# A two-layer mixture-of-experts kernel: inversion sums, first loads and the first mixes of the last stage at other places in the engines' orders

### Which function is being tuned?

```python
def _L0_cond_ref(x, t_emb, router_W, router_bias, w1, w3, w2, W1e, W2e):
    shared = silu(xf @ w1) * (xf @ w3) @ w2
    s = sigmoid(concatenate([xf, tf], -1) @ router_W)
    _, topk_idx = top_k(s + router_bias, 2)          # gates: chosen s, normalised
    h = gelu(einsum('nc,ech->enh', xf, W1e))
    routed = einsum('ne,enc->nc', combine, einsum('enh,ehc->enc', h, W2e))
    return (shared + routed) / 3
def _L0_ffn_ref(x, Wr, br, W1, b1, W2, b2):
    top_p, top_i = top_k(softmax(x @ Wr + br), 2)
    y = relu(x @ W1[e] + b1[e]) @ W2[e] + b2[e]      # for the chosen experts
    return sum of the chosen y, weighted with top_p
def _L1_cond_ref(Efou, y, weight):
    w = weight * y / 16, each row divided by its norm
    return einsum('boi,bil->bol', w, Efou reshaped)  # the "mix"
def _L1_ffn_ref(x, W1, b1, W2, b2):
    return relu(x @ quantise(W1).T + b1) @ quantise(W2).T + b2
x = x + _L0_ffn_ref(_L0_cond_ref(x, cond_1024, ...), ...)
x = x + _L1_ffn_ref(_L1_cond_ref(x, cond_1024, ...), ...)
```

### Which lines change?

- The first group of x is loaded ahead of everything else, and all eight groups ahead of the shared ffn's first weights (`w13`); these are split into high and low parts after all of x. The square root and reciprocal of the mix's norms move from the first groups of x into the expert tiles.
- In the first shared ffn, the downs of group 0 stand after ups 5 and 6 (before: 4 and 5), of group 1 after 9 and 10 (before: 8 and 9). The eight inversion sums stand after ups 6, 7, 8, 8, 8, 9, 10, 10 (before: 7, 7, 8, 8, 9, 9, 10, 10).
- In the beats, the last of the four inversion sums of a half stands one beat earlier, and tile 16 is combined with the second half and no longer in a gap of the first.
- Steps 0 to 2 of the last loop, with `mix(0)` to `mix(2)` and what goes with them on the other engines, stand beside the ffn steps 73, 75 and 77 (of 0 to 80); the preparation of the first five token tiles begins two steps earlier. `zf`, `zT_hi`, `zT_lo` get a place of their own.

```diff
+        down_after = {5: (0, 0), 6: (0, 2), 9: (1, 0), 10: (1, 2)}
+        invert_after = (6, 7, 8, 8, 8, 9, 10, 10)
...
-        combine_beat[HT + 3] = HT
-        combine_beat.update({SHARED_BEATS - 2 + i * 4 // 3: HT + 1 + i for i in range(HT - 1)})
+        combine_beat.update({SHARED_BEATS - 2 + i * 4 // 3: HT + i for i in range(HT)})
...
-        invert_beat = [[b + 6, b + 7, b + 7, b + 8] for b in shift_beat]
+        onehot_beat = [[b + 5, b + 6, b + 6, b + 7] for b in shift_beat]
+        invert_beat = [[b + 6, b + 7, b + 7, b + 7] for b in shift_beat]
...
-        prep_step = {FT + 16 + 4 * t: t for t in range(AHEAD)}
+        prep_step = {FT + 14 + 4 * t: t for t in range(AHEAD)}
+
+        FIRST = 3
+        lead_step = {HALVES * FT - 5 + 2 * i: i for i in range(FIRST)}
...
-                for g in range(3):
+                load_x(0)
+                sp.dma_start(rW_f, rW).then_inc(rw_in, 16)
...
+                for g in range(2, NG):
                     load_x(g)
                 sp.dma_start(w13_f, w13).then_inc(w13_in, 16)
-                for g in range(3, NG):
-                    load_x(g)
                 sp.dma_start(w2_f, w2).then_inc(w2_in, 16)
...
-                        if 7 <= n < 11:
-                            invert_cond(2 * (n - 7))
-                            invert_cond(2 * (n - 7) + 1)
-                        if g and j < 2:
+                        for i in range(2 * HT // BATCH_COLS * 2):
+                            if invert_after[i] == n:
+                                invert_cond(i)
+                        if n in down_after:
                             pe.wait_ge(shw_lo, 2)
-                            shared_down(g - 1, 2 * j)
-                            shared_down(g - 1, 2 * j + 1)
+                            shared_down(*down_after[n], 0)
+                            shared_down(*down_after[n], 1)
...
                     if 0 <= s - 3 < HALVES * FT:
                         down(CT + s - 3)
+                    if s in lead_step:
+                        mix(lead_step[s])
                     route_pe(SHARED_BEATS + s)
...
-                for s in range(NT + 5):
+                for s in range(FIRST, NT + 5):
                     if 0 <= s - 3 < NT:
                         e_up_pe(s - 3)
...
-                    if g == 3:
-                        act.wait_ge(w13_in, 16)
-                        nc.scalar.activation(f2(w13_hi), w13_f, ACT.Copy).then_inc(shw_hi, 1)
+                act.wait_ge(w13_in, 16)
+                nc.scalar.activation(f2(w13_hi), w13_f, ACT.Copy).then_inc(shw_hi, 1)
...
+                    if s == 28:
+                        act.wait_ge(nrm_sum, 1)
+                        nc.scalar.activation(nrm[:], nrm[:], ACT.Sqrt).then_inc(root_done, 1)
...
+                    if s in lead_step:
+                        last_step(lead_step[s])
+
+
+                for s in range(FIRST, NT + 6):
+                    last_step(s)
```

More of the change, by code:

```diff
@@ L174, in program @@
         ob = take([P, RING // 2, D], F)
+        zf = take([P, 2, KC, P], F)
+        zT_hi, zT_lo = take([P, 2, KC, PAIR], H), take([P, 2, KC, PAIR], H)
         take = room(spare[:])
@@ L188, in program @@
         take = room(W1f[:].rearrange("p a e n -> p (a e n)"))
-        zf = take([P, 2, KC, P], F)
-        zT_hi, zT_lo = take([P, 2, KC, PAIR], H), take([P, 2, KC, PAIR], H)
         hf = take([P, 2, CH, PAIR], F)
@@ L275, in _ @@
             def _(sp):
[L277 to L280, removed]
                 def load_x(g):
@@ L285, in load_x @@
                     sp.dma_start(xstage[:, g % XS], xT[:, g]).then_inc(xT_in[g % XS], 16)
-                for g in range(3):
+                load_x(0)
+                sp.dma_start(rW_f, rW).then_inc(rw_in, 16)
+                sp.dma_start(rWc_sb, rWc).then_inc(rw_in, 16)
+                sp.dma_start(condT, cond).then_inc(rw_in, 16)
+                load_x(1)
+                sp.dma_start(cf[:], constf).then_inc(consts_in, 16)
+                for g in range(2, NG):
                     load_x(g)
                 sp.dma_start(w13_f, w13).then_inc(w13_in, 16)
-                for g in range(3, NG):
-                    load_x(g)
                 sp.dma_start(w2_f, w2).then_inc(w2_in, 16)
-                sp.wait_ge(nrm_done, 1)
-                sp.dma_start(norm_d, nrm[:]).then_inc(nrm_out, 16)
                 for e in range(E):
@@ L324, in _ @@
                         load_weights(LS + T // 4)
+                    if T == 36:
+                        sp.wait_ge(nrm_done, 1)
+                        sp.dma_start(norm_d, nrm[:]).then_inc(nrm_out, 16)
                     store_y(T)
@@ L359, in to_mix, with last_dma @@
                                          xm_tok[bb * SEQ:(bb + 1) * SEQ, t % RING, qh]).then_inc(xm_in[t % XM], 16)
+                def last_dma(s):
+                    t = s + AHEAD
+                    if t + 3 < NT:
+                        load_xr(t + 3)
+                    if t - 1 < NT:
+                        to_mix(t - 1)
                 for s in range(HALVES * FT + 3):
@@ L386, in _ @@
                             to_mix(t - 1)
+                    if s in lead_step:
+                        last_dma(lead_step[s])
                     if s >= 3:
                         store_y(CT + s - 3)
[L391 to L397, removed]
+                for s in range(FIRST, NT + 8):
+                    last_dma(s)
                     if s >= 7 and s - 7 < NT:
@@ L488, in _ @@
                         gather_z(prep_step[s + 4])
+                    if s - 1 in prep_step and prep_step[s - 1] >= AHEAD - 2:
+                        gather_z(prep_step[s - 1] + 2)
                     if s in prep_step:
@@ L491, in _ @@
                         mod_lo(prep_step[s])
-                for s in range(-2, NT):
-                    if AHEAD <= s + AHEAD + 2 < NT and s + 2 >= 0:
+                for s in range(NT):
+                    if s + AHEAD + 2 < NT:
                         gather_z(s + AHEAD + 2)
-                    if 0 <= s and s + AHEAD < NT:
+                    if s + AHEAD < NT:
                         add_c2(s + AHEAD)
@@ L570, in shared_up, with shared_down @@
                     last.then_inc(sh_up, 1)
-                def shared_down(g, u):
+                def shared_down(g, u, more=0):
+                    u += more
                     m = g * GT + u
@@ L764, in _ @@
                         pose_x(CT)
[L767 to L781, removed]
                 def mix(t):
@@ L799, in mix @@
                     last.then_inc(e_mix, 1)
+                for s in range(HALVES * FT + 3):
+                    if 0 < s < HALVES * FT:
+                        pose_x(CT + s)
+                    if 0 <= s - 1 < HALVES * FT:
+                        up(CT + s - 1)
+                    if 0 <= s - 2 < HALVES * FT:
+                        pose_h(CT + s - 2)
+                    if 0 <= s - 3 < HALVES * FT:
+                        down(CT + s - 3)
+                    if s in lead_step:
+                        mix(lead_step[s])
+                    route_pe(SHARED_BEATS + s)
+                    combine_pe(SHARED_BEATS + s)
+                    if s == FT + 4:
+                        pe.wait_ge(ones_done, 1)
+                        pe.wait_ge(abs_done, 2)
+                        MM(bank[7][:, 0:2], onesf[:], asum[:], start=True, stop=True).then_inc(sum_done, 1)
                 def e_up_pe(t):
@@ L880, in _ @@
                 x_high(1)
-                act.wait_ge(nrm_sum, 1)
-                nc.scalar.activation(nrm[:], nrm[:], ACT.Sqrt).then_inc(root_done, 1)
                 for g in range(2, NG):
@@ L923, in _ @@
                     shared_high(n)
-                    if n % SC < 2 and n >= SC:
-                        for u in range(2):
-                            shared_result((n // SC - 1) * GT + n % SC * 2 + u)
+                    if n in down_after:
+                        g, u = down_after[n]
+                        shared_result(g * GT + u)
+                        shared_result(g * GT + u + 1)
                 for u in range(GT):
@@ L1024, in mod_hi, with mixed_hi, last_mix @@
                                          xm[:, t % 2, :].rearrange("p (q n) -> p q n", q=2), ACT.Copy).then_inc(e_xmhi, 1)
-                for s in range(HALVES * FT + 2):
+                def mixed_hi(t):
+                    b, pr = t % 2, t // 2 % 2
+                    act.wait_ge(e_zf, t + 1)
+                    if b == 0 and t >= 4:
+                        act.wait_ge(e_up, (t - 2) * CH)
+                    nc.scalar.activation(zT_hi[:, pr, :, b * P:(b + 1) * P], zf[:, b], ACT.Copy).then_inc(e_zhi, 1)
+                def last_mix(s):
+                    if 0 <= s - 1 < NT:
+                        mixed_hi(s - 1)
+                    if s + AHEAD < NT:
+                        mod_hi(s + AHEAD)
+                for s in range(HALVES * FT + 3):
                     if 0 < s < HALVES * FT:
```

(39 more changed lines are left out.)

### What does the profiler show before the change?

The page is one execution under the profiler, slowest core; times in us unless marked ns, Lnnn a source line. Parts: engine busy times, 40 slices in busy tenths (PEclk is TensorE's granted clock), DMA queues, the critical chain, the costliest instruction groups (busy, mean ns, idle before and its releaser), DMA issues.

```text
span 811.6 us, 19369 instructions
## 1 busy us (share of the span) xinstructions
PE 724.9 (89%) x6270; PEld 535.9 (66%) x6270; DVE 549.5 (68%) x1096; ACT 405.0 (50%) x852; POOL 343.9 (42%) x346
## 2 busy tenths in 40 slices
PE   4877879999999999777999999999999778888998
PEld 2345567777776566455776777777777567676786
DVE  3684657767664676735787855686666678888854
ACT  5752255656554566324544334433333366666674
POOL 0000055555550774036652222244644467777500
PEclk9998899999999999979999999999999899999999
DMA  8710026566642447016552222555643334444311
GB/s 297 281 54 0 1 83 206 180 209 188 203 129 68 128 138 246 4 53 229 157 157 83 68 81 83 147 143 157 171 121 111 105 99 130 128 124 120 93 48 46
DMA packets 74651, 102.92 MB, mean 127 GB/s; under 512 B 12128, under 2 KB 60576, under 8 KB 73920
## 3 DMA queue, kind: packets, MB, share of 16 engines
q1 hardware_dynamic: 59968, 64.46, 24.7%
q0 software_dynamic: 13296, 36.32, 16.5%
q10 hardware_dynamic: 1296, 0.91, 0.4%
HBM read 69.47 MB, written 27.98 MB: 120 GB/s over the span
## 4 chain that ended last, share of the span: by engine, by line
PE 62%; DVE 13%; ACT 11%; issue 9%; DMA 3%; POOL 1%; SPq 0%; DVEq 0%; ACTq 0%; POOLq 0%
PE bank L655 6%; PE bank L657 5%; PE bank L656 5%; PE bank L671 5%; PE bank L689 5%; PE bank L691 5%; PE bank L690 5%; ACT W1f L1064 4%; PE bank L567 2%; PE bank L569 2%; PE bank L568 2%; DVE work L1551 2%; PE bank L580 2%; PE bank L634 2%; PE bank L581 2%
## 5 line engine op out<-in xcount | busy, mean ns | idle before, releaser
L424 POOL DMA_INDIRECT xg<-in_x,gather_cond x71 | 82.2, 1157 | 160.6 <-DVE gather_cond L1279 99.3
L424 POOL DMA_INDIRECT xg<-cond_out,gather_ffn x78 | 76.0, 975 | 166.3 <-PE bank L634 115.5
L956 ACT ACTIVATE hb_hi<-bank 128x512 f16<-128x512 f32 (+1 forms) x149 | 73.4, 492 | 83.3 <-PE bank L671 83.3
L1372 DVE TENSOR_TENSOR hs<-bank,xT_sb 128x512 f32<-128x512 f32 x78 | 53.9, 691 | 50.1 <-PE bank L657 46.5
L689 PE MATMUL bank<-W2f,hb_hi 128*128 x312 | 85.0, 273 | 0.2 <-DVE hb_lo L1381 0.2
L690 PE MATMUL bank<-W2f,hb_lo 128*128 x312 | 85.0, 273 | 0.0
L691 PE MATMUL bank<-W2f,hb_hi 128*128 x312 | 85.0, 273 | 0.0
L814 PE MATMUL bank<-W1f,hidden 128*128 128x256 f16 x256 | 62.0, 285 | 23.0 <-DVE W1f L1586 23.0
L435 POOL DMA_INDIRECT We<-cond_experts_out,slot_cond x64 | 65.5, 1023 | 38.6 <-DMA cond_experts_out<-yo 19.4
L671 PE MATMUL bank<-cf,hs 128*128 128x128 f32 x454 | 74.2, 273 | 6.1 <-DVE hb_lo L1381 4.8
L671 PEld LDWEIGHTS bank<-cf,hs 128*128 128x128 f32 x454 | 56.2, 141 | 23.7 <-DVE hs L1372 7.8
(11 more groups left out here) (235 smaller groups left out, 1976.7 us busy)
## 6 DMA issues: line engine op xcount, KB each, us to landing
ffn_experts_out<-yo SPq DMA_DIRECT2D x78, 128.0 KB, 1.9
cond_experts_out<-yo SPq DMA_DIRECT2D x71, 128.0 KB, 2.1
spare<-in_wexp SPq DMA_DIRECT2D x16, 512.0 KB, 4.3
W1f<-in_xT SPq DMA_DIRECT2D x8, 512.0 KB, 8.2
W1f<-in_wexp SPq DMA_DIRECT2D x8, 512.0 KB, 5.0
cond_out<-We SPq DMA_DIRECT2D x32, 128.0 KB, 2.0
We<-norms SPq DMA_DIRECT2D x8, 512.0 KB
spare<-in_x SPq DMA_DIRECT2D x32, 128.0 KB
```

Source lines behind the costliest of these rows:

```text
L424: pool.indirect_dma_start(out=to, out_offset=None, in_=src, in_offset=bass.IndirectOffsetOnAxis(ap=idx[:, t:t + 1], axis=0),).then_inc(x_i ...
L956: nc.scalar.activation(f2(hb_hi[:, T % 2, 0:n // P]), o[:, 0:n], how).then_inc(hhi_done, 1)
```

### How fast was the old version?

| | |
|---|---|
| time, median of 3 (range) | 822.97 us (811.65 to 823.89) |
| profiled execution: time, span | 813.47 us, 811.6 us |
| TensorE matmul busy | 724.9 us (89%) |
| TensorE weight load | 535.9 us (66%) |
| VectorE / ScalarE / GpSimd busy | 549.5 / 405.0 / 343.9 us |
| chain that ended last, by engine | PE 62%, DVE 13%, ACT 11%, issue 9%, DMA 3% |

### What did the forecast say?

TensorE, busy 89% of the span, sets the pace; only its idle time and lowered clock in four places can be won. Terms of 4, 3, 4, 4 and 4 us sum to 19 us, giving 799 us, range 787 to 812 us.

### Faster or slower?

The kernel now needs 1.6% less time.

| | before | after |
|---|---|---|
| time, median of 9 runs (range) | 815.06 us (810.94 to 823.89) | 802.37 us (801.09 to 807.18) |
| ratio, 95% interval | | 0.9841 (0.9811 to 0.9871) |
| profiled execution: time, span | 813.47 us, 811.6 us | 805.48 us, 803.5 us |

The kernel became 1.6% faster, clear of noise and short of 2%. The profiled execution after is one of the longer of its nine, and that of before one of the shorter of its own, so the two traces are 8.1 us apart where the medians are 12.7 us apart. The traces show where the time moved; the ratio says how much.

What follows compares the result with a forecast made beforehand.

Steps and rivals of the forecast that it cites:

- a gain of over 2%: Whole kernel: faster by over 2%, chance 0.52, against 0.45 for within 2% and 0.03 for slower by over 2%.
- The start: Kernel start: with x ahead of the w13 split, the logits end earlier and w13 ends the stage; 4 us won.
- The first shared ffn: First shared ffn: another up fills most of a 3.48 us wait, 3 us; single sums free code buffers earlier, 4 us.
- The gathers of the second layer: Around 341 to 372 us: first gathers wait for the inverse list; its last sum moves ahead of two downs, 4 us.
- The last stage: Start of the last stage: three earlier mixes hide TensorE's first fill, the second pair's fill stays; 4 us net.
- The way to the other side: Ffn tiles and first shared ffn: VectorE's 14.7 us delay TensorE in full and a sum stalls; gains gone, about 830 us.
- lead steps: Mixes done beside the last ffn tiles: their VectorE waits for mixes and gathers fall between the tiles' evictions, 14.7 us work.
- the tripled sum: First shared ffn, behind up 8: the three inversion sums there stall on their codes; no separate size given.

### Why was the prediction right in its direction and range, and wrong in its steps?

The main cause of the measured gain, 0.9841 of the time before (12.7 us by the medians), is two new orders on TensorE. In the first shared ffn another up stands ahead of each group's downs, and the inversion sums stand singly where their codes are ready: 9.5 us. Three steps of the last stage stand beside the last ffn tiles: 10.3 us won behind them and 4.0 us paid beside them. Of these 15.8 us net, the trace shows 7.7 us given back by other parts of the change: 3.4 us by the moved square root, 4.3 us around the second layer's routing. That leaves 8.1 us, the difference of the two profiled executions; the other 4.6 us up to the 12.7 us of the medians no trace here places. The prediction took 19 us off; its 799 us stand close to the measured 802.37 us and the range of 787 to 812 us holds it, but it held a gain of over 2% for the likelier case, and it was 1.6%. That the sum came so close is in part luck: two terms were too small, two came to nothing or less, and a loss of 3.4 us was not in it.

- **The start, 4 us forecast, 0.07 us measured.** The step said that with x loaded ahead of w13 the logits end earlier and the first shared up comes 4 us sooner. It looked at what left the path (2.29 us of VectorE's split) and not at what the same edit put behind x: the constants landed 7.88 us after their issue, the logits began at 17.21 us in place of 13.92 us. With the constants first again and x still ahead of w13, the first shared up came at 30.54 us in place of 33.31 us (33.31 to 34.47 us in five traces with the changed order of the loads). The mechanism was right and worth 2.8 us; the order of the other loads cancelled it.
- **The first shared ffn, 3 + 4 us forecast, 9.5 us measured.** The direction and the reasons hold, and the term was somewhat too small. With the downs alone put back the first expert tile came 5.8 us later (counted from the first shared up), with the sums alone put back 3.0 us later. Part of this is TensorE's granted clock: from the first shared up to the first expert tile, traces with the same changed order took 64.7 us at 1.00, 67.5 to 67.9 us at 0.95 and 69.2 us at 0.93. At like clock the downs are worth 4.3 us, the sums 2.7 to 3.1 us and both 8.0 us, close to the 7 us forecast. TensorE's 3.48 us ahead of the first down is what the downs' move wins directly. Sums that stand earlier because the downs stand later add to it: VectorE waited 16.4 us for the buffers of its codes before the change, 7.5 us after, and 11.0 or 12.2 us with either half undone. Sums and downs were counted as two separate terms, and they feed the same loop between the two engines. In time, only the downs' part can be told from noise: 0.9914 with them back, against 0.9841.
- **The gathers of the second layer, 4 us forecast, none left.** The inverse list did come earlier, and the third ffn tile gained 3.1 us on the first. But VectorE, in order, then stood 7.78 us for a gather of the combination, and TensorE 6.3 us behind it: the first nine ffn tiles took 34.02 us, and 32.87 us before the change. That gather ran while 2 MB of the last ffn's weights were being loaded. With these loads 18 steps later (and the constants first at the start) the wait was 2.99 us, 6.8 us came back, and the nine tiles took 27.76 us, 5.1 us less than before the change. So the gain was there to be had; how much of the 5.1 us the earlier list wins and how much the later loads alone would, is open, since no run has the old places of the sums and of tile 16's combination together with the later loads. The Trainium skill, page "DMA: Bandwidth & Descriptors", section "Queues, rings and completion order", says that a DMA engine takes turns between its queues packet by packet; a bulk load on another queue would then slow a gather without blocking it. The 7.78 and 2.99 us agree with that, and do not show the turns themselves. The second half's routing cost another 2.9 us between the 21st and the 31st tile (40.56 us, in place of 37.64 us before and 37.63 us with the old places put back): there the last sum stands in the step of its own code, TensorE waits 0.91 us for it, and the matmuls behind run at 0.43 us each where those of the next tile take 0.22 us. In the trace with the constants first and the weights later the same wait was 0.94 us, the granted clock stayed at 1.00, and these tiles took 38.92 us: some 1.3 us are the new order's, some 1.6 us the lower clock's. With the old places put back the kernel as a whole was not slower (0.9799, interval 0.9745 to 0.9854, against 0.9841). The step failed because it followed the list to the first gathers and not on to the next thing that VectorE waits for, and because it read one half where the edit acts on both.
- **The square root, not forecast at all, -3.4 us.** It was listed with the change and priced at nothing. In the expert tiles it stands between two Gelus, so ScalarE loads a table twice, 1.28 us each. The 29th to 36th tile took 17.68 us in place of 14.33 us, and with the root at its old place 14.24 us. The kernel then took 0.9788 of the time before (0.9714 to 0.9863), which overlaps the 0.9841 (0.9811 to 0.9871) of the change. The Trainium skill, page "ScalarE: Activation LUTs", section "What ACT_TABLE_LOAD costs", gives some 1283 ns for the load, which the trace confirms, and a further drain of about 1380 ns, which it does not show: the root starts 0.02 us after the load ends. With the two loads in their place and the granted clock at 1.00 the same tiles took 16.93 to 17.06 us in five other traces, so 2.6 to 2.8 us are the loads, and the other 0.7 us or so go with TensorE's clock of 0.90 over these tiles in the trace of the changed kernel.
- **The last stage, 4 us net forecast, 6.3 us measured.** The parts were right: with three mixes beside the last ffn tiles TensorE's fill ahead of the first up product (4.28 us with the three steps behind the ffn tiles again) and the lowered clock behind it (matmuls of 0.42 us in place of 0.27 us) go, the second pair's fill stays (4.40 us), and the moved work costs 4.0 us in the ffn tiles. By time the run without the lead was 0.9870 (0.9806 to 0.9934), which doesn't separate it; the 6.3 us rest on the lengths of the two stages, 128.98 and 172.62 us without the lead, 132.9 to 133.1 and 162.1 to 162.7 us in six traces with it.

The way to the other side, that lead steps and the tripled sum stall TensorE in full, did not come: the tripled sum waited 0.47 us for its last code, and the three lead steps cost 4.0 us, not the 14.7 us of VectorE work.

What stays open: how much the sums alone are worth in time, and why the stage between the expert and the ffn tiles, whose TensorE program six of the traces share, varies between 105.9 and 109.8 us; the granted clock differs between these traces, and no run isolates that.

### What carries over to other kernels?

When work moves in an engine's order, price what now waits behind it as well as what it leaves: here a constant of 184 KB behind two loads of x cancelled what x ahead of w13 won, and a root between two Gelus took back some 3 us that other moves had won. A gain is only kept if the next wait on the path is another's; follow the chain at least one wait past the one that the change removes, through in-order engines and their DMAs. Subtracting the start times of the same tiles in two traces shows a give-back at once, where totals by engine (724.9 and 724.2 us of TensorE work) show nothing; compare only stretches that hold the same work, and look at the granted clock in each before a difference is put down to the program.

### What did the runs show of the hardware?

A change of ScalarE's tables and back among tiles that TensorE paces cost 2.6 to 2.8 us at a granted clock of 1.00 (five traces) and 3.4 us where TensorE's granted clock was 0.90 beside it (one trace), for 2 x 1.28 us of loading. A pair of gathers of 128 rows held VectorE 7.78 us while 2 MB came in on another queue and 2.99 us without. Behind a wait of 0.91 us the up products took 0.43 us each (from 464.9 us) where those of the next tile took 0.22 us (at 469.6 us), and the stretch was 2.9 us longer than without that wait. The clock fell there in five of the six traces with this wait; in the sixth the wait was 0.94 us, the clock stayed at 1.00, and the stretch was 1.3 us longer. From the first shared up to the first expert tile, one order of the same work took 64.7 us at a granted clock of 1.00 and 69.2 us at 0.93.
